# Decoder layer on eight cores: the second key block is loaded and split before the first rotation, the last query unit is turned on GpSimd, and rows, weights and the last products are put in a new order

**Profile.** The page is one execution under the profiler, slowest core; times in us unless marked ns, Lnnn a source line. Parts: engine busy times, 40 slices in busy tenths (PEclk is TensorE's granted clock), DMA queues, the critical chain, the costliest instruction groups (busy, mean ns, idle before and its releaser), DMA issues.

```text
span 258.2 us, 3619 instructions; the slowest of 8 cores (253.1 to 258.2 us)
## 1 busy us (share of the span) xinstructions
PE 241.3 (93%) x1200; PEld 149.4 (58%) x1200; DVE 184.3 (71%) x266; ACT 144.9 (56%) x268; POOL 145.2 (56%) x159
## 2 busy tenths in 40 slices
PE   7989979994999999999999999999999998999991
PEld 7868758642444444444887788754444443558850
DVE  2479899962568889865696148878588799367853
ACT  3556644283556668653587235198577675725623
POOL 2099872536809988460078018109999884507254
PEclk9999999998699999999999999999999999999999
DMA  6997899693410040019518459783000000000004
GB/s 143 297 334 250 190 208 272 173 218 91 94 32 1 4 162 3 3 16 354 203 81 195 110 118 206 189 189 97 3 2 3 1 5 0 0 3 3 0 0 162
DMA packets 12266, 28.50 MB, mean 110 GB/s; under 512 B 4437, under 2 KB 4695, under 8 KB 11480
## 3 DMA queue, kind: packets, MB, share of 16 engines
q1 hardware_dynamic: 12248, 28.28, 40.9%
HBM read 14.44 MB, written 1.05 MB: 60 GB/s over the span
## 4 chain that ended last, share of the span: by engine, by line
PE 66%; DVE 12%; POOL 7%; issue 5%; DMA 3%; ACT 3%; SPq 2%; DVEq 0%; ACTq 0%; POOLq 0%
PE g L1432 12%; PE x L1310 10%; PE o_acc L1336 10%; PE g L1270 8%; PE g L1290 6%; PE x L1391 6%; PE s_acc L1352 6%; DMA k_stack<-prob 3%; PE x L1276 3%; DVE acc L1011 2%; SPq L332 2%; POOL w_lo L600 2%; PE x L1549 2%; POOL inv_sum L512 1%; PE x L1536 1%
## 5 line engine op out<-in xcount | busy, mean ns | idle before, releaser
L954 DVE TENSOR_REDUCE neg_max<-x 128x2 f32<-128x1024 f32 x64 | 75.7, 1215 | 18.6 <-PE x L1310 18.5
L736 ACT ACTIVATE prob<-g 128x512 f32<-128x512 f32 x112 | 60.9, 596 | 36.1 <-PE g L1432 31.8
L1432 PE MATMUL g<-q_stack,k_stack 98*128 98x512 f32 x128 | 48.7, 450 | 5.3 <-ACT prob L736 4.0
L1432 PEld LDWEIGHTS g<-q_stack,k_stack 98*128 98x128 f32 x128 | 22.4, 193 | 41.6 <-ACT prob L736 25.2
L1310 PE MATMUL x<-k_stack,q_stack 96*128 96x512 f32 x128 | 39.2, 409 | 0.1
L528 POOL TENSOR_TENSOR acc<-res,prob 128x512 f32<-128x512 f32 x16 | 21.6, 1368 | 18.9 <-PE s_acc L1352 11.8
L528 POOL TENSOR_TENSOR acc<-prob 128x512 f32<-128x512 f32 x16 | 21.6, 1373 | 17.2 <-ACT prob L736 11.6
L1336 PE MATMUL o_acc<-prob,values 128*32 128x512 f32 x224 | 30.7, 620 | 0.2
L1310 PEld LDWEIGHTS x<-k_stack,q_stack 96*128 96x128 f32 x128 | 23.9, 193 | 7.1 <-DVE neg_max L954 1.3
L540 POOL TENSOR_TENSOR acc<-acc,prob 128x512 f32<-128x512 f32 x18 | 24.2, 1359 | 3.0 <-ACT prob L736 2.2
L559 POOL TENSOR_TENSOR ln<-bn_mv,eps 128x1 f32<-128x1 f32 x12 | 3.1, 259 | 31.4 <-DVE bn_mv L1045 31.4
(11 more groups left out here) (186 smaller groups left out, 447.5 us busy)
## 6 DMA issues: line engine op xcount, KB each, us to landing
k_stack<-prob SPq DMA_DIRECT2D x42, 128.0 KB, 2.4
q_stack<-o_hi SPq DMA_DIRECT2D x16, 128.0 KB, 2.7
q_stack<-acc SPq DMA_DIRECT2D x14, 128.0 KB, 2.3
prob<-xT SPq DMA_DIRECT2D x4, 256.0 KB, 5.9
prob<-a_wq SPq DMA_DIRECT2D x4, 256.0 KB, 9.3
acc<-rotary SPq DMA_DIRECT2D x2, 512.0 KB, 8.5
res<-rotary SPq DMA_DIRECT2D x2, 512.0 KB, 11.6
raw<-a_wv SPq DMA_DIRECT2D x1, 1024.0 KB, 10.4
```

Of the source, the lines that this page charges most:

```text
L736: act.activation(p_tile(layer, n)[:, c], G[i % NG][:, :], ACT.Exp, scale=SCALE).then_inc(g_evac, 1)
L954: dve.reduce_max(neg_max[:, a % 2, col:col + 2], X[n % NX][:, :].rearrange("p (t k) -> p t k", t=2), AX.X, negate=True).then_inc(x_done, 1)
L1432: pe.matmul(g_bank(("score", layer, n, c))[:, :], k_stack[0:98, slot, P * kt:P * kt + P], q_stack[0:98, slot, :], start=True, stop=True).t ...
```

**Old kernel.**

| before | |
|---|---|
| median of 3 runs | 260.16 us (259.02 to 270.05) |
| profiled execution | 260.03 us, span of the slowest core 258.2 us |
| spans of the eight cores | 253.1 to 258.2 us, clock 0.980 to 0.999 |
| busy, share of the span | PE 93%, DVE 71%, ACT 56%, POOL 56% |
| chain that ended last | PE 66%, DVE 12%, POOL 7%, issue 5%, DMA 3%, ACT 3%, SPq 2% |
| granted clock, 62 to 64 us, 64 to 68 us, 68 to 72 us | 0.62, 0.50, 0.84; elsewhere up to 80 us 1.00 |
| PE busy, 60 to 62 us | 0 |
| what the DMA engines moved, 44 to 48, 48 to 52, 52 to 56, 56 to 58, 58 to 60, 60 to 62 us | 264, 114, 200, 244, 236, 73 GB/s |
| PE waits for the low parts of the value weights, 34 to 38 us | 1.3 us in 2 waits |
| ACT wait for the last copy of `k_stack`, ahead of step 2 | 4.1 us, until 62.2 us |

**Computes.**

```python
x   # (8, 512, 512): eight sequences of 512 tokens, width 512, 16 heads of 32
def attn(x):                                  # self-attention with rotated queries and keys
    q, k, v = x @ Wq + bq, x @ Wk + bk, x @ Wv + bv
    q, k = rope(q), rope(k)                   # pairs of neighbours turned by cos and sin over the whole width
    p = softmax(einsum('bhqd,bhkd->bhqk', qh, kh) / sqrt(32))
    return (p @ vh).reshape(b, s, 512) @ W0 + b0
x = layernorm(x + attn(x))
x = layernorm(x + xattn(x, ctx, ctx))         # cross-attention, no biases
h = relu((x @ Win + bin)[..., None] * W1 + b1)    # 64 units, 16 inner
x = layernorm(x + ((h * W2).sum(-1) + b2) @ Wout + bout)
```

**Patch.** In the queue of loads the key block 1 stands before the table 0, and the later key blocks each come one place earlier; ScalarE and GpSimd split key block 1 before the first rotation. VectorE only swaps the last query unit (into a buffer in SBUF in place of a PSUM bank); GpSimd multiplies it by sin, adds, and subtracts the rounded part. The value products of the first two tiles take the products with high weights first. In the DMA queue the rows of the first maxima now stand before the first query copies of the second half and the two loads of the next key weights. ScalarE rounds those weights after steps 2, 3, 6 and 7 in place of 0 to 3. At the end of the cross-attention the output products come in another order, and GpSimd in place of VectorE subtracts one half of the last group. One scalar of the layer norm is left out for the last tile, and the low part of the output bias moves from VectorE to GpSimd.

```diff
...
-            return (O_ACC, S_ACC)[i % 2]
+            return prob[:, 2, 0] if i == UNITS - 1 else (O_ACC, S_ACC)[i % 2][:, :]
...
                 elif layer == CROSS:
-                    sp.wait_ge(unit_split, UNITS + CROSS_DVE)
+                    sp.wait_ge(unit_split, UNITS - 1 + CROSS_DVE)
+                elif half:
+                    sp.wait_ge(last_split, 1)
                 else:
-                    sp.wait_ge(unit_split, KT * half + KT)
+                    sp.wait_ge(unit_split, KT)
                 hi, lo = parts(layer, "q")
...
             for t in range(KT):
-                if t:
-                    load_block("k", t)
                 load_block("q", t)
+                if t == 0:
+                    load_block("k", 1)
                 sp.dma_start(tables[t], d["rotary"][t]).then_inc(table_in[t], 16)
+                if 0 < t < KT - 1:
+                    load_block("k", t + 1)
             load_raw("v0", d["a_wv"])
...
-            stack_first_keys(SELF, 0, range(2))
-            stack_queries(SELF, 0, range(2))
+            for a in range(2):
+                stack_first_keys(SELF, 0, (a,))
+                stack_queries(SELF, 0, (a,))
             stack_first_keys(SELF, 0, (2,))
...
             stack_first_keys(SELF, 1, range(1))
+            max_rows(SELF, 0)
             stack_queries(SELF, 1, range(1))
             load_next_keys(0)
-            max_rows(SELF, 0)
             load_next_keys(1)
...
                     for c in range(pool_heads(g)):
+                        if g == 1 and c == pool_heads(g) - 1:
+                            scale_out(layer, 0)
                         pool.wait_ge(g_evac, GI["score", layer, KT * g + 2, c] + 1)
...
                                            ALU.add).then_inc(acc_added, 1)
-                        if g == ALL_ADDED or g == 1:
+                        if g == ALL_ADDED:
                             pool.wait_ge(acc_added, acc_count(q, 2, c))
-                    if g == 1:
-                        scale_out(layer, 0)
                     between(g)
...
                     pool.tensor_tensor(ln[:, t, 0:1], mv[:, t, 1:2], eps[:, :], ALU.add).then_inc(ln_small, 1)
-                    pool.tensor_tensor(ln[:, t, 1:2], mv[:, t, 0:1], minus_one[:, :], ALU.mult).then_inc(ln_small, 1)
-                    pool.wait_ge(ln_small, 4 * n + 1)
+                    base, short = small_count(layer, t), layer > SELF and t == QT - 1
+                    if not short:
+                        pool.tensor_tensor(ln[:, t, 1:2], mv[:, t, 0:1], minus_one[:, :], ALU.mult).then_inc(ln_small, 1)
+                    pool.wait_ge(ln_small, base + 1)
                     pool.tensor_tensor(ln[:, t, 2:3], ln[:, t, 0:1], neg_half[:, :], ALU.pow).then_inc(ln_small, 1)
-                    pool.wait_ge(ln_small, 4 * n + 3)
+                    if short:
+                        continue
+                    pool.wait_ge(ln_small, base + 3)
                     pool.tensor_tensor(ln[:, t, 3:4], ln[:, t, 1:2], ln[:, t, 2:3], ALU.mult).then_inc(ln_small, 1)
+            block_low("k", 1)
             times_cos(0)
-            block_low("k", 1)
+            block_low("q", 1)
             times_cos(1)
-            block_low("q", 1)
             block_low("k", 2)
...
             times_cos(6)
-            split_low("v0", 1, 3)
+            split_low("v0", 1, 2)
             times_cos(7)
-            split_low("v0", 3, KT)
+            split_low("v0", 2, KT)
+            turned, last = rotor(UNITS - 1), UNITS - 1
+            pool.wait_ge(swapped, UNITS)
+            pool.tensor_tensor(turned, turned, tables[KT - 1][:, 1], ALU.mult).then_inc(last_sin, 1)
+            pool.wait_ge(last_sin, 1)
+            pool.wait_ge(cos_done, UNITS)
+            pool.tensor_tensor(turned, turned, work_of(SELF, last)[1], ALU.add).then_inc(last_turned, 1)
+            pool.wait_ge(part_hi_done, UNITS)
+            pool.tensor_tensor(parts_of(SELF, last)[1], turned, parts_of(SELF, last)[0], ALU.subtract).then_inc(last_split, 1)
             for k in range(KT):
...
             pool.wait_ge(o0_lo, KT)
+            pool.wait_ge(bo_hi, 1)
+            pool.tensor_tensor(o_raw[0:1, :].bitcast(F32R), o_raw[0:1, :], inv_sum[0:1, :],
+                               ALU.subtract).then_inc(bo_lo, 1)
...
             attention(CROSS, between_cross)
+            pool.wait_ge(half_hi, 2)
+            pool.tensor_tensor(o_lo[:, NGRP - 1, HALVES[1]], inv_sum[:, HALVES[1]], o_hi[:, NGRP - 1, HALVES[1]],
+                               ALU.subtract).then_inc(half_split, 1)
             ln_scalars(CROSS)
...
-                act.wait_ge(turned_unit, i + 1)
+                if i == UNITS - 1:
+                    act.wait_ge(last_turned, 1)
+                else:
+                    act.wait_ge(turned_unit, i + 1)
                 if i == 0:
...
                     act.wait_ge(x_lo_done, KT)
-                act.activation(parts_of(SELF, i)[0], rotor(i)[:, :], ACT.Identity).then_inc(part_hi_done, 1)
+                act.activation(parts_of(SELF, i)[0], rotor(i), ACT.Identity).then_inc(part_hi_done, 1)
...
-                    act.wait_ge(turned_unit, UNITS)
+                    act.wait_ge(turned_unit, UNITS - 1)
+                if layer == SELF and t == 1:
+                    act.wait_ge(cos_done, UNITS)
+                    act.wait_ge(swapped, UNITS)
+                if layer == SELF and t == QT - 1:
+                    act.wait_ge(last_turned, 1)
                 act.activation(values[:, t], G[n % NG][:, :], ACT.Copy).then_inc(g_evac, 1)
...
                             act.wait_ge(q_first_in, 48)
+                        if layer == SELF and n == 1 and c == 0:
+                            act.wait_ge(last_split, 1)
                         i = GI["score", layer, n, c]
...
             block_high("q", 0)
+            block_high("k", 1)
             act.wait_ge(small_in, 16)
             unit(SELF, 0)
-            block_high("k", 1)
+            block_high("q", 1)
             unit(SELF, 1)
             round_unit(0)
-            block_high("q", 1)
             block_high("k", 2)
...
             round_unit(5)
-            for k in range(1, KT):
+            split_tile("v0", 1)
+            unit(SELF, 7)
+            for k in range(2, KT):
                 split_tile("v0", k)
-            unit(SELF, 7)
             round_unit(6)
-            round_unit(7)
             value(SELF, 0)
             value(SELF, 1)
+            round_unit(7)
+            value(SELF, 2)
             act.wait_ge(o_raw_in, 16)
...
             act.activation(inv_sum[0:1, :].bitcast(F32R), o_raw[0:1, :], ACT.Identity).then_inc(bo_hi, 1)
-            value(SELF, 2)
             value(SELF, 3)
...
-                if n < KT:
-                    split_tile("k1", n)
+                if n in (2, 3, 6, 7):
+                    split_tile("k1", n - 2 - 2 * (n > 3))
                 if 11 <= n < 11 + KT:
...
             block_low("q", 0)
-            for i in range(UNITS):
+            for i in range(UNITS - 1):
                 swap(i)
...
                 rotated(i)
+            swap(UNITS - 1)
             reduce(SELF, 0, 0)
-            low_unit(UNITS - 1)
+            low_unit(UNITS - 2)
             reduce(SELF, 0, 1)
-            def low_bias(s):
-                if s == NC:
-                    dve.wait_ge(bo_hi, 1)
-                    dve.tensor_tensor(o_raw[0:1, :].bitcast(F32R), o_raw[0:1, :], inv_sum[0:1, :],
-                                      ALU.subtract).then_inc(bo_lo, 1)
-            lead(SELF, low_bias, 1)
+            lead(SELF, 1)
...
             inverse_half(1)
-            low_half(1)
             for t in range(QT):
...
+            def value_order(layer, m):
+                if layer == CROSS or m >= 6 * KT:
+                    t, n = divmod(m, 3 * KT)
+                    k, part = divmod(n, 3)
+                    return t, n, k, part
+                if m < 4 * KT:
+                    t, n = divmod(m, 2 * KT)
+                    k, part = divmod(n, 2)
+                    return t, n, k, 2 * part
+                t, k = divmod(m - 4 * KT, KT)
+                return t, 2 * KT + k, k, 1
             def value_products(layer, first, last):
...
                 for m in range(first, last):
-                    t, n = divmod(m, 3 * KT)
+                    t, n, k, part = value_order(layer, m)
                     key = ("v", layer, t)
                     out = g_bank(key) if n == 0 else G[GI[key] % NG]
-                    k, ts = n // 3, slice(P * t, P * t + P)
-                    if layer == SELF and t == 0 and n % 3 == 0:
+                    ts = slice(P * t, P * t + P)
+                    if layer == SELF and t == 0 and n < 2 * KT and part == 0:
+                        pe.wait_ge(raw_hi, 4 * RAW["v0"] + k + 1)
+                    if layer == SELF and t == 0 and n >= 2 * KT:
                         pe.wait_ge(raw_lo, 4 * RAW["v0"] + k + 1)
```

(43 more changed lines are left out.)

**Predicted.** TensorE, busy 93% of the span, was taken as the bound, leaving only its few waits and the half-clock stretch to give back; 260.2 - 0.5 (front) - 0.5 (end) = 259.2 us, range 256.0 to 262.2.

**Outcome.** The kernel now needs 0.69% more time.

The changed kernel takes 260.69 us (median of 20 runs, 259.70 to 274.48) against 259.41 us of the kernel before in the same comparison. The ratio is 1.0069 with a 95% interval of 1.0044 to 1.0093: slower by 0.7%, about 1.8 us, where 1 us less had been forecast. The ratio leaves out executions in which the cores of one die ran at a lower clock (274.48 us is one), so it is not the quotient of the two medians. The profiled execution took 261.84 us, its slowest core 260.1 us.

A forecast was written before the change was run, and what follows sets the result against it.

The forecast's parts named there:

- the lead becomes about 3 us shorter: Before attention step 0, paced by TensorE and VectorE: first maxima negated, and step 2 reached by TensorE, about 3 us earlier.
- the terms that it named: In the lead: VectorE loses about 2.1 us, early key block perhaps 0.6 us, no 1.3 us wait for low weights.
- the gain is swallowed at step 2: Last key copy still lands at about 62 us; the wait of 3.7 us grows to about 6.5, swallowing the lead's gain.
- the front: The lead and the wait ahead of attention step 2, put together at 0.5 us gained.
- The 2.4 us of extra issues: Three query copies (3 x 0.6 us) and a 512 KB load (0.5 us) delay key-copy issue relative to the maxima.
- two prices, bytes and issues: Delay of the last key copy: 2.4 us by issues, or 3.7 us for 0.9 MB at some 240 GB/s.
- the half clock behind it stays: TensorE's stretch at half clock behind the wait ahead of step 2 remains as before; no change booked.
- the end gains 0.5 us: At the end three products (0.7 us) move into the wait for the last halves; its 0.3 us wait goes: about 0.5 us.
- these three terms: Front 0.5 us gained, half clock behind step 2 unchanged, end about 0.5 us gained.

**Why the prediction was wrong.**

**The main cause.** The change puts the rows of the first maxima ahead of three query copies (384 KB) and 512 KB of key weights in the DMA queue. This work used to be moved while the queue would have waited for the maxima; now it stands between the maxima and the last key copy, for which step 2 of the attention waits. With this order alone undone in the changed kernel the ratio to the kernel before fell from 1.0069 to 0.9935 (257.9 us); with this order alone put into the kernel before it rose to 1.0199 (264.6 us). With the rows first but both weight loads moved behind the key copies the changed kernel took 258.4 us, ratio 0.9910. So the order of the queue costs 1.3 to 2.0% and turns a gain of 0.65% into a loss of 0.7%.

**Right: the lead becomes about 3 us shorter.** The forecast was about 3 us, although the terms that it named add up to 4.0 us. On the slowest core the rows were issued at 44.79 us in place of 47.72, and step 0 began 3.8 us earlier in the median core.

**Right in kind, wrong in size: the gain is swallowed at step 2.** The forecast put the last key copy at about 62 us as before, and still booked 0.5 us of gain for the front, for which it gave no reason; the copy came at 63.25 us on the slowest core (before 62.01) and 0.5 us later than before in the median core. The 2.4 us of extra issues were right on the slowest core, but two of the nine key issues took 1.1 and 1.5 us in place of 0.6, which had not been counted. Of the forecast's two prices, bytes and issues, bytes are the main one: with both weight loads behind the key copies, 1 MB and two issues less, step 2 came 4.1 us earlier than in the changed kernel, and by the price of the issues it would have been 1.1 us.

**The step that failed: "the half clock behind it stays".** The forecast read the slowest core alone, which had its clock halved behind a wait of 3.7 us already, and took the cost as paid on all. Two of the eight cores had kept full clock throughout before, and two more had it back by step 2. In the changed kernel TensorE stands still for 6.6 to 8.2 us on six cores, and 2.1 and 2.9 us on the other two after a wait of over 2 us at step 0. All eight were slower behind it: step 2 to the first copy-out took 11.1 to 12.7 us, in place of 9.7 to 12.2, and the median core lost another 1.7 us. On core 0 the wait at step 2 grew from 0.7 to 6.6 us, the granted clock fell to 0.50 (1.2 GHz), and that way grew from 9.7 to 12.4 us, 2.7 us, though the key copy was only 0.4 us later. Over the 19 executions that the ratio counts no core of the changed kernel had a mean clock above 0.986, while of the kernel before about half the cores had 0.99 or more. The Trainium skill ("TensorE: Matmul & The Clock Gate", section "HAM oscillation — how this bites in real kernels") describes the same chain, a wait for a DMA that throttles TensorE so that the next work starts cold; the trace agrees, with 0.50 granted from 60 to 68 us on this core.

Two runs take the wait ahead of step 2 away and leave the same path. With the old order put back, the changed kernel waited for the rows ahead of step 0 instead, all eight cores took 9.6 to 9.9 us from step 2 to the copy-out, and 2.2 of the 3.0 us by which the copy-out came earlier are this. When 28 small multiplications filled that wait, the five cores whose wait they covered kept 1.00 and took 9.7 us for the same way; the time of that kernel (ratio 1.0040, 1.0002 to 1.0079) can't be told from the changed one, as on three cores the filler delayed real work. So it is shown on single cores that this way takes 9.7 us at full clock and up to 2 to 3 us more at half clock; how much of the whole 1.8 us the clock makes is read from the landmarks of one profile of each kernel and not isolated by a time.

**Right: the end gains 0.5 us.** The way from the last copy-out to the last matrix products went from 39.13 to 38.65 us in the median core, and by as much within 0.05 us on the others.

**The sum.** In the median core: 0.5 us by the later copy, 1.7 us by the slower way behind it, 0.5 us back at the end, 1.7 us together; the measured ratio is worth 1.8 us. The forecast had -0.5, 0 and -0.5 us for these three terms.

**What fell.** On the slowest core of the changed kernel ScalarE's roundings, moved to steps 6 and 7, seemed to cost another 0.7 us. With all four put into the wait the ratio was 1.0061 (1.0024 to 1.0099) against 1.0069, no difference that can be told; only two cores of eight show such a delay.

**What to carry to other kernels.**

A queue that serves in order has idle time too, and a transfer that nobody awaits is free only there: before a short, urgent transfer is moved ahead, look which longer ones it pushes out of the idle time and in front of the next one awaited. When an early stage becomes faster but the transfer it waits for does not, the wait only grows, and on TensorE the longer wait can also slow what comes behind it, here by up to 2.7 us on a core. Read such a wait on all cores, because the slowest core may have paid already what the others are about to.

**What the runs showed of the hardware.**

- An 8 KB transfer took 1.8 us from issue to landing with little else in the queue (the rows in the changed kernel, core 0) and 6.1 us behind a 512 KB load and query copies. A page that bears on it is the Trainium skill's "DMA: Bandwidth & Descriptors", section "Two DMAs through the same engine are not ordered", which says that descriptors within one queue of one DMA engine start in order; the 6.1 us agree.
- A copy of 128 KB usually takes SyncE 0.6 us to issue, but behind 1.4 MB issued within 3 us single issues took 1.1 and 1.5 us, and nine of them 7.7 us in place of 5.6 us.
- In the kernel before, the clock fell on cores whose TensorE waited 1.2 to 3.7 us ahead of step 2 (cores 1, 2, 5 and 6) and stayed at 1.00 on two others after waits of 0.7 and 1.2 us (cores 0 and 3): the same wait of 1.2 us did both. Ahead of step 0 it fell after 1.6 and 2.1 us (cores 7 and 4) and not after 1.9 us (core 0). So the length of one wait alone does not tell whether the clock falls.
- Left open: where TensorE waited less in the self-attention, the way between the third and fourth copy-out took 80.3 to 82.3 us in place of the 80.3 to 80.4 us of the kernel before (with the old order put back in the changed kernel, and with its wait filled). It gives back 0.6 and 0.8 us in the median core, with small waits for GpSimd's and ScalarE's work between 135 and 150 us; the reason was not looked for.
